# One unrolled stream of steps in place of a loop of passes with barriers

## The chip, the cores and the metric

The kernel runs on one core of a Trainium2 chip. The metric is the device time of one execution in microseconds (us), as the median of three runs. Five engines work side by side, each with its own list of instructions: PE does matrix products and transposes, DVE elementwise work, reductions, maxima and sums, ACT activation functions and copies, POOL here only issues gathers, and SP issues plain transfers. Engines meet through semaphores: an instruction adds to a counter when it is done, and another engine waits until the counter has reached a number. DMA queues move data between memory and the on-chip buffers.

## The reference

The input is `x` (64 graphs, 128 tokens, 128 numbers each) and an adjacency matrix per graph. Four layers run one after the other, each with a graph part and a feed-forward part, both on a layer-normalised input and both added back to `x`.

- Layer 0: a convolutional message-passing network with a gated recurrent unit, then a mixture of 8 experts.
- Layer 1: graph attention over neighbours, then a router with 6 experts.
- Layer 2: attention with a mask, then a product-key memory, which is what counts here:

```python
scores, idx = top_k(sim, 16)                      # per token, 8 heads, two halves of the key
score = scores[0][..., :, None] + scores[1][..., None, :]
final_scores, pk_idx = top_k(score, 16)           # 16 rows of the table per token and head
kv_scores = softmax(final_scores)
k = einsum('bnhk,bnhkd->bnhd', kv_scores, keys_table[ind])
v = einsum('bnhk,bnhkd->bnhd', kv_scores, values_table[ind])
out = softmax(causal(q @ k.T)) @ v @ Wo           # 128 tokens of one graph at a time
```

- Layer 3: a graph network that adds up neighbours, then a router with 8 experts.

So each token fetches 8 x 16 = 128 rows of a table (key and value side by side, 256 numbers). For one graph, a tile of 128 tokens, that is 128 gathers of 128 rows each; for the whole input it is 64 x 128 = 8192 gathers.

## The kernel before

Four graphs make a group (512 tokens, four tiles), and 16 groups make the input. A pass works on three groups at once. The front of group p goes through `l0gnn`, `l0ffn`, `l1gnn`, `l1ffn`, `l2gnn` and `search` (the layers up to the two 16-best lists of the memory). For group p-1, the middle, the table rows are gathered and summed and the attention of tiles 0 to 2 is done. For group p-2 the tail is done: the attention of its last tile, `l3gnn`, `l3route` and `l3experts`, and the result is stored. The order within a full pass is: attention of the last tile, `l0gnn`, `l0ffn` and `l1ffn` with the stages between, attention of tiles 0, 1 and 2 put between the later ones, then `l3route`, and at the end the experts of the tail beside the lookups of tiles 0 and 1 of the group in front ("early"). A lookup turns the 16-best lists of a tile into 128 row numbers per token (`idx_cur`) and 128 weights (`wgt_cur`). The lookups of tiles 2 and 3 ("late") run inside `l0ffn` and `l1ffn` of the next pass.

There are 18 passes: 0 and 1 as blocks of their own, 2 to 15 as the body of a hardware loop, 16 and 17 again as blocks. Each ends in a barrier of all engines that also clears every semaphore, so that each pass counts from zero. Before the barrier, `x_mid` is copied to `x_old`, `x_cur` to `x_mid`, the transposed adjacency likewise, and POOL waits for its last sum and resets the semaphores of its queue.

POOL (`gather_pool`, line 1113) issues 512 gathers per pass into a ring of 24 slots (line 1121). Before the first gather of tiles 2 and 3 it waits for that tile's row numbers, and before each gather that reuses a slot for the sum that read it. DVE (`sum_dve`, line 1128) multiplies each gathered slot by its weights and adds it up in `kv`: one sum per gather, the first of each head on line 1139, the other 15 on line 1142. `kv` holds two tiles, so the sums of a tile must wait until the attention of the tile two before has read it (`free`).

What sets the order on DVE is a running number of sums that are due. Stages call `fill(n)` between their own instructions; the number grows by `n * PACE` and the sums up to it are placed there:

```python
            due = [0.0]
            done = [0]
            def sums(upto):
                while done[0] < min(total, free[0] * PER_TILE, upto):
                    sum_dve(dve, done[0], tail)
                    done[0] += 1
                due[0] = max(due[0], done[0])
            def fill(n):
                due[0] += n * PACE
                sums(int(due[0]))
```

`PACE` is 0.8. `total` is 512 in passes that gather and 0 in the others. `due` and `done` are made anew in every pass, and each pass ends with `sums(total)`. The order is fixed when the program is built: an instruction of DVE that stands behind a sum runs behind it, whether or not the gather has landed.

Of the kernel before, what the change touches and what calls it, by code (L numbers as in the profile page):

```python
# [6 lines left out]
F32 = mybir.dt.float32  # L22
# [5 lines left out]
P = 128  # L28
# [3 lines left out]
GROUPS = B // GRAPHS  # L32
# [51 lines left out]
class Steps:  # L84


    def __init__(self, sem, names):
# [4 lines left out]
    def at(self, name, turn=0):  # L92

        return self.value[name] + turn * self.count


def build(nc, x_d, adj_d, table_d, wbig_d, cols_d, rows_d, b2_d, out_d):
# [3 lines left out]
    with ExitStack() as ctx:  # L101
# [39 lines left out]
        x_cur = sb("x_cur", [P, T])  # L141
        x_mid = sb("x_mid", [P, T])
        x_old = sb("x_old", [P, T])
        adj_row = sb("adj_row", [P, T])
        adjT = sb("adjT", [P, T])
        adjT_mid = sb("adjT_mid", [P, T])
        adjT_old = sb("adjT_old", [P, T])
        xn = sb("xn", [P, T])
        xnT = sb("xnT", [P, T])
        xnT_mid = sb("xnT_mid", [P, T])  # L150
# [5 lines left out]
        bn_st = sb("bn_st", [P, GRAPHS, 6])  # L156
        bn_mv = sb("bn_mv", [P, GRAPHS, 2])
        std = sb("std", [P, GRAPHS])
        rstd = sb("rstd", [P, GRAPHS])
        tmps = sb("tmps", [P, 7 * T])  # L160
        tmp = [tmps[:, k * T:(k + 1) * T] for k in range(7)]
        h1pad = sb("h1pad", [P, GRAPHS, P + 2 * PAD])

        sml = [sb(f"sml{k}", [P, GRAPHS, 8]) for k in range(5)]
        idx8 = sb("idx8", [P, GRAPHS, 8], U32)
        col4 = [sb(f"col4{k}", [P, GRAPHS]) for k in range(4)]
        expert_wT = sb("expert_wT", [8, T])

        coord, coord_sq, sq_row, coord_m2 = tmp[5][0:3, :], tmp[4][0:3, :], tmp[6][0:1, :], expert_wT[0:3, :]
# [8 lines left out]
        cand, code = (tmp[k][:, 0:HEADS * CAND].rearrange("p (h c) -> p h c", h=HEADS) for k in (4, 5))  # L178
        fscore, pos, posf, fidx = (tmp[6][:, k * PER_TILE:(k + 1) * PER_TILE].rearrange("p (h k) -> p h k", h=HEADS)
# [14 lines left out]
        xq_last = sb("xq_last", [P, P])  # L194

        ps = [ctx.enter_context(nc.psum_tensor(f"ps{k}", [P, 512], F32))[:] for k in range(8)]
# [4 lines left out]
        x_in = sem("x_in")  # L201
# [6 lines left out]

        def steps(stage, pe, act, dve):
            return tuple(Steps(sem(f"{stage}_{e}"), n) for e, n in (("pe", pe), ("act", act), ("dve", dve)))  # L210

        LN_P, LN_A, LN_D = ["xnT"], ["std", "xnT"], ["var", "xn"]
        G0 = steps("l0gnn", ["adjT", *LN_P, "h1", "s", "sq", "conv", "dist", "msg", "nmp", "gh", "r", "z", "gi", "o"],
                   ["adjT", *LN_A, "h1", "s", "sq", "xconv", "exp", "msg", "nmp", "r", "z", "n"],
                   [*LN_D, "s2", "conv", "A", "pre_n", "o", "x"])

# [50 lines left out]
        def x_of(e, experts):  # L267
# [3 lines left out]
        F0 = moe_steps("l0ffn", ["gate"], [], [], 8, 2, 2)  # L271
        F1 = moe_steps("l1ffn", ["rh", "gate"], ["rh", "exp", "exp2"], ["max", "gap"], 6, 1, 3)
        F3 = moe_steps("l3ffn", ["gate", "xn2T"], ["exp", "std2", "xn2T"], ["max", "var2", "xn2"], 8, 4, 2)
        G1 = steps("l1gnn", [*LN_P, "hT", "h", "hA", "e", "hp"], [*LN_A, "hT", "h", "hA", "exp", "hp", "coeff"],
                   [*LN_D, "e", "att", "logit", "x"])
        G2 = steps("l2gnn", [*LN_P, "v", "q", "k", "s", "pT", "oT", "y"], [*LN_A, "v", "q", "k", "exp", "pT", "oT"],
                   [*LN_D, "s", "p", "x"])
        blk = range(8)
        PK = steps("search", [*LN_P, *[n for b in blk for n in (("q", b), ("sim", b, 0), ("sim", b, 1))]],
                   [*LN_A, *[n for b in blk for n in (("q", b), ("sim", b))]],  # L280
                   [*LN_D, *[("top", b) for b in blk], "num"])

        EARLY = steps("early", [], ["w"], [(n, g) for g in (0, 1) for n in ("gap", "idx")])
        LATE = steps("late", [], [("w", 2), ("w", 3)], [(n, g) for g in (2, 3) for n in ("gap", "idx")])
        AT = steps("attend", ["q0", "q1", "k0", "k1", "s0", "s1", "pT0", "pT1", "o0", "o1", "y"],
                   ["q0", "q1", "k0", "k1", "e0", "e1", "pT0", "pT1", "o0", "o1"],
                   ["s0", "s1", "p0", "p1", "x"])
        G3 = steps("l3gnn", [*LN_P, "agg", "h0", "h1", "y"], [*LN_A, "h0", "h1"], [*LN_D, "h", "x"])

        def v4(ap):  # L290
            return ap.rearrange("p (g d) -> p g d", g=GRAPHS)
# [16 lines left out]


        def ln_dve(dve, ch, S, x, out, fill):  # L310
            Pe, A, D = S
            for g in range(GRAPHS):
                ins = nc.vector.bn_stats(bn_st[:, g, :], tok(x, g))  # L313
            ch.link(ins)
            for g in range(GRAPHS):
                ins = nc.vector.bn_aggr(bn_mv[:, g, :], bn_st[:, g, :])  # L316
            ins.then_inc(D.sem, 1)
            fill(4)
            dve.wait_ge(A.sem, A.at("std"))
            ch.link(nc.vector.reciprocal(rstd, std))  # L320
            for g in range(GRAPHS):
                ins = nc.vector.tensor_scalar(tok(out, g), tok(x, g), bn_mv[:, g, 0:1], rstd[:, g:g + 1],  # L322
                                              ALU.subtract, ALU.mult)
            ins.then_inc(D.sem, 1)
            dve.wait_ge(D.sem, D.at("xn"))

        def ln_act(act, S, var="var"):
            Pe, A, D = S
            act.wait_ge(D.sem, D.at(var))
            nc.scalar.activation(std, bn_mv[:, :, 1], ACT.Sqrt, bias=eps_col[:, 0:1]).then_inc(A.sem, 1)  # L330

        def xnT_act(act, S, to=xnT):
            Pe, A, D = S
            act.wait_ge(Pe.sem, Pe.at("xnT"))
            nc.scalar.copy(to, ps[0]).then_inc(A.sem, 1)  # L335

        def ln_pe(pe, S):
            Pe, A, D = S
            pe.wait_ge(D.sem, D.at("xn"))
            for g in range(GRAPHS):  # L340
                ins = nc.tensor.transpose(tok(ps[0], g), tok(xn, g), ident)  # L341
            ins.then_inc(Pe.sem, 1)
# [4 lines left out]
        def bias_row(out, row, n):  # L347

            return mm(out, ones[0:1, :], row.unsqueeze(1).to_broadcast([1, GRAPHS, n]), True, False)

        def chunk(ap, k, n=P):
            return ap[:, k * n:(k + 1) * n]

        def l0gnn_pe(pe):
            Pe, A, D = G0
            pe.wait_ge(adj_in, 16)
            for g in range(GRAPHS):  # L360
                ins = nc.tensor.transpose(tok(ps[1], g), tok(adj_row, g), ident)
# [8 lines left out]
            for k in range(TAPS):  # L370
                ins = mm(ps[2], chunk(W("c2"), k), h1pad[:, :, k:k + P], k == 0, k == TAPS - 1)
# [1171 lines left out]
```

## Time and profile before

| | us |
|---|---|
| three runs, lowest, median, highest | 11185.85, 11193.97, 11200.51 |
| profiled execution, its span | 11204.7 |
| POOL busy (8205 instructions) | 8131.5 (73%) |
| DVE busy | 7686.1 (69%) |
| PE busy | 5006.3 (45%) |
| ACT busy | 2342.3 (21%) |

The busy times are of the profiled execution, which took 11204.7 us by its span, 10.7 us over the median of the runs. An engine's busy time leaves out what it spends on waits, on branches and on issuing transfers; POOL's own row counts the gathers.

### The profile page before, as it was taken

How to read it: one execution, taken by the hardware profiler on the slowest of the kernel's cores; microseconds unless marked ns; L12 is line 12 of the kernel's file. 1: busy time of each engine (PE TensorE's matmuls, PEld its weight loads, DVE VectorE, ACT ScalarE, POOL GpSimd, SP SyncE). 2: the span in 40 equal slices, each digit the busy share in tenths (PEclk: the TensorE clock that was granted, in tenths of full speed). 3: DMA queues.
4: the chain of work that ended last, by engine and by line, in shares of the span. 5: the costliest groups of instructions: out<-in, count | busy, mean ns of one | idle time of the engine just before them, and what ended most of it. 6: DMA issues, size and time to landing. Idle time of an engine off the chain costs nothing. (4 is left out here: it accounts for less than half of the span.)

```text
span 11204.7 us, 94665 instructions
## 1 busy us (share of the span) xinstructions
PE 5006.3 (45%) x21440; PEld 3393.5 (30%) x21440; DVE 7686.1 (69%) x28314; ACT 2342.3 (21%) x4381; POOL 8131.5 (73%) x8205
## 2 busy tenths in 40 slices
PE   6432535354444435445354454535445364454206
PEld 3221323232333323323232333323323232233104
DVE  4775686766768676686766767676686766767634
ACT  2111212122222212212122222212222122222102
POOL 0577777777777777777777777777777777777774
PEclk7655666576666757667576666757666576666557
DMA  1233333333333333333333333333333333333332
GB/s 46 80 103 101 102 100 101 104 100 103 101 102 102 101 102 100 102 102 101 103 99 103 100 102 103 101 102 101 102 102 101 103 100 103 101 101 102 100 105 62
DMA packets 419804, 1106.17 MB, mean 99 GB/s; under 512 B 131897, under 2 KB 156609, under 8 KB 418754
## 3 DMA queue, kind: packets, MB, share of 16 engines
q0 software_dynamic: 393216, 1074.27, 33.1%
q1 hardware_dynamic: 25922, 24.91, 0.7%
q8 instruction: 188, 3.08, 0.1%
q14 instruction: 478, 3.92, 0.1%
HBM read 1094.46 MB, written 4.19 MB: 98 GB/s over the span
## 5 line engine op out<-in xcount | busy, mean ns | idle before, releaser
L1121 POOL DMA_INDIRECT ring<-in_table_dram,idx_cur x8192 | 8129.5, 992 | 2952.6 <-issue 2471.7
L1142 DVE SCALAR_TENSOR_TENSOR kv<-ring,wgt_cur,kv 128x256 f32<-128x256 f32 x7680 | 3493.6, 481 | 2511.7 <-DMA ring<-in_table_dram,idx_cur 2460.8
L345 PE MATMUL ps<-wbig,tmps 128*128 128x128 f32 (+1 forms) x8832 | 1277.9, 327 | 1023.0 <-ACT tmps L966 767.2
L345 PEld LDWEIGHTS ps<-wbig,tmps 128*128 128x128 f32 (+1 forms) x8832 | 1216.8, 237 | 1635.7 <-ACT tmps L966 948.6
L345 PE MATMUL ps<-xnT,wbig 128*128 128x512 f32 (+2 forms) x1248 | 922.0, 837 | 55.6 <-ACT xnT L335 43.2
L341 PE MATMUL ps<-ident,xn 128*128 128x128 f32 x512 | 142.2, 433 | 1249.1 <-DVE xn L322 1249.1
L526 ACT ACTIVATE tmps<-ps,cols 128x512 f32<-128x512 f32 x608 | 418.0, 687 | 1141.2 <-PE ps L345 1141.2
L345 PE MATMUL ps<-xnT_mid,wbig 128*128 128x128 f32 x768 | 174.5, 419 | 790.0 <-DVE place L1010 592.1
L1139 DVE TENSOR_SCALAR kv<-ring,wgt_cur 128x256 f32<-128x256 f32 x512 | 179.8, 356 | 447.1 <-DMA ring<-in_table_dram,idx_cur 431.5
L341 PEld LDWEIGHTS ps<-ident,xn 128*128 128x128 f32 x512 | 91.2, 216 | 1280.7 <-DVE xn L322 1276.5
L345 PE MATMUL ps<-at_k,wbig 128*128 128x512 f32 x512 | 318.0, 707 | 203.7 <-DVE at_k L548 203.7
L345 PEld LDWEIGHTS ps<-xnT_mid,wbig 128*128 128x128 f32 x768 | 163.2, 323 | 801.5 <-issue 786.4
L345 PE MATMUL ps<-xq_last,wbig 128*128 128x128 f32 x256 | 59.3, 425 | 722.5 <-issue 483.7
L971 ACT COPY simb<-ps 128x512 f32<-128x512 f32 x256 | 137.5, 589 | 1165.8 <-DVE place L1010 1104.0
L345 PE MATMUL ps<-tmps 128*128 128x128 f32 x1280 | 237.5, 348 | 286.8 <-DVE tmps L838 205.7
L1061 DVE TENSOR_TENSOR simb<-tmps 128x1600 f32<-128x1600 f32 (+1 forms) x192 | 327.8, 1707 | 2.3
L1197 ACT ACTIVATE at_q<-ps 128x512 f32<-128x512 f32 x64 | 38.2, 597 | 1381.8 <-PE ps L345 1381.8
L1064 DVE TENSOR_REDUCE tmps<-simb 128x32 f32<-128x1600 f32 (+1 forms) x192 | 326.5, 1701 | 0.2
L345 PE MATMUL ps<-at_q,wbig 128*128 128x512 f32 x512 | 302.2, 682 | 46.7 <-DVE at_q L548 46.6
L345 PEld LDWEIGHTS ps<-xnT,wbig 128*128 128x128 f32 (+2 forms) x1248 | 253.3, 246 | 225.5 <-issue 106.2
L345 PEld LDWEIGHTS ps<-tmps 128*128 128x128 f32 x1280 | 211.2, 252 | 345.5 <-DVE tmps L838 209.7
L345 PE MATMUL ps<-tmps,wbig 128*128 128x512 f32 x480 | 296.7, 729 | 14.6 <-DVE tmps L1272 14.6
(251 smaller groups left out, 9130.6 us busy)
## 6 DMA issues: line engine op xcount, KB each, us to landing
ring<-in_table_dram,idx_cur POOLq DMA_INDIRECT x8192, 2.8
wbig<-in_wbig_dram SPq DMA_DIRECT2D x1, 10027.0 KB, 29.4
x_cur<-in_x_dram SPq DMA_DIRECT2D x16, 256.0 KB, 3.8
adj_row<-in_adj_dram SPq DMA_DIRECT2D x16, 256.0 KB, 4.1
out_dram<-x_old SPq DMA_DIRECT2D x16, 256.0 KB, 3.0
wbig<-in_wbig_dram SPq DMA_DIRECT2D x1, 1793.5 KB
cols<-in_cols_dram SPq DMA_DIRECT2D x1, 202.5 KB
rows<-in_rows_dram SPq DMA_DIRECT2D x1, 2.6 KB
```

The lines of the kernel that those rows point to most:

```text
L341: ins = nc.tensor.transpose(tok(ps[0], g), tok(xn, g), ident)
L345: return nc.tensor.matmul(out, lhsT, rhs, start=start, stop=stop, skip_group_check=True)
L526: nc.scalar.activation(hidden[n % 3], ps[n % 2], ACT.Gelu, bias=C(bias, n)).then_inc(A.sem, 1)
L971: ins = nc.scalar.copy(simb[:, b % 2, 4 * hh:4 * hh + 4, :], v4(ps[2 + hh]))
L1061: ch.link(nc.vector.tensor_tensor(look, code[:, hs, 0:n].unsqueeze(2).to_broadcast(shape), posf[:, hs, ks].unsqueeze(3).to_broadcast(shape ...
L1064: ch.link(nc.vector.tensor_reduce(fidx[:, hs, ks], look, AXX, ALU.min, apply_absolute_value=True))
L1121: pool.indirect_dma_start(ring[:, n % RING, :], None, table_d, bass.IndirectOffsetOnAxis(idx_cur[:, c:c + 1], 0))\
L1139: nc.vector.tensor_scalar(acc, ring[:, n % RING, :], w, None, ALU.mult).then_inc(sums_done, 1)
L1142: nc.vector.scalar_tensor_tensor(acc, ring[:, n % RING, :], w, acc, ALU.mult, ALU.add)\
L1197: nc.scalar.mul(at_buf[f][0], ps[at_bank[f][0]], float(P) ** -0.5).then_inc(A.sem, 1)
```

## The change

The passes become one Python loop that is unrolled into a single block: one list of steps, `order`, for all 18 passes, in nearly the order from before (the attention of the last tile now stands behind `l0gnn`). There is one barrier, at the very end. Semaphores are never cleared; each stage of each group gets numbers that count on from the last (`base`). Buffers rotate: three of `x` and of the transposed adjacency, two of the queries' input, in place of the copies at the end of a pass. Signals are given per tile: a tile's gathers wait for the row numbers of that tile, its weights are normalised for one tile at a time, and a lookup waits for the sums of the tile whose slot it overwrites before it writes weights. POOL runs through all 8192 gathers in one loop and no longer resets its queue. On SP the load of the next group's `x` stands behind the store of the finished group.

```diff
     def __init__(self, sem, names, base):
         self.sem = sem
-        self.value = {n: k + 1 for k, n in enumerate(names)}
-        self.count = len(names)
+        self.value = {n: base + k + 1 for k, n in enumerate(names)}
...
+        x_bufs = [sb(f"x{k}", [P, T]) for k in range(3)]
+        adjT_bufs = [sb(f"adjT{k}", [P, T]) for k in range(3)]
+        xq_bufs = [sb(f"xq{k}", [P, T]) for k in range(2)]
...
         def lookup_dve(dve, ch, fill, t, between=lambda s: None):
...
+            if t >= GRAPHS:
+                dve.wait_ge(sums_done, (t - GRAPHS + 1) * PER_TILE)
...
-        def early_dve(dve, ch, fill, gather, tail):
-            Pe, A, D = PK
-            if gather:
-                dve.wait_ge(sums_done, 2 * PER_TILE)
...
         def gather_pool(pool):
-            for n in range(GRAPHS * PER_TILE):
+            for n in range(B * PER_TILE):
                 t, k, h = n // PER_TILE, n % PER_TILE // HEADS, n % HEADS
-                if n % PER_TILE == 0 and t >= 2:
-                    pool.wait_ge(LATE[2].sem, LATE[2].at(("idx", t)))
+                if n % PER_TILE == 0:
+                    pool.wait_ge(lookup[t][2].sem, lookup[t][2].at("idx"))
                 if n >= RING:
                     pool.wait_ge(sums_done, n - RING + 1)
...
-            pool.wait_ge(sums_done, GRAPHS * PER_TILE)
-            pool.dma_reset(range(ring_full[0].num, ring_full[-1].num + 1))
...
-                    due = [0.0]
-                    done = [0]
-                    free = [1 if tail else 2]
...
-                        while done[0] < min(total, free[0] * PER_TILE, upto):
-                            sum_dve(dve, done[0], tail)
...
-                    sums(total)
-                    if tail:
-                        dve.wait_ge(x_out, 16)
-                    if gather:
-                        ch.link(nc.vector.tensor_copy(x_old, x_mid))
-                    if front:
-                        nc.vector.tensor_copy(x_mid, x_cur)
-            nc.all_engine_barrier(sems_to_clear=all_sems)
-        one_pass(0, True, False, False)
-        one_pass(1, True, True, False)
-        with nc.Fori(2, GROUPS) as i:
-            one_pass(i, True, True, True)
...
+        order = [step for p in range(PASSES) for step in pass_of(p)]
...
+                for p in range(PASSES):
+                    if p < len(groups):
...
+                        sp.dma_start(v4(x_of_group(gr)), x_d[here].rearrange("g n d -> n g d"))\
+                            .then_inc(x_in[p % 3], 16)
+                        if p >= 1:
+                            last, name = END_OF[p - 1]["adj"]
+                            sp.wait_ge(last.sem, last.at(name))
...
+                    if p >= 2:
...
+                        last, name = END_OF[p - 2]["l3experts"]
+                        sp.wait_ge(last.sem, last.at(name))
+                        sp.dma_start(out_d[here].rearrange("g n d -> n g d"), v4(x_of_group(gr))).then_inc(x_out, 16)
+                        sp.wait_ge(x_out, 16 * (p - 1))
...
+                due, done, looked, attended = [0.0], [0], [0], [0]
+                def sums(upto):
+                    while done[0] < min(looked[0] * PER_TILE, (attended[0] + 2) * PER_TILE, upto):
+                        sum_dve(dve, done[0])
+                        done[0] += 1
+                    due[0] = max(due[0], done[0])
+                def fill(n):
+                    due[0] += n * PACE
+                    sums(int(due[0]))
+                for step in order:
+                    kind, what = step[:2]
+                    if kind == "attend":
+                        sums((what + 1) * PER_TILE)
+                        attend_dve(dve, ch, what, fill)
+                        attended[0] += 1
+                    elif kind == "late":
+                        lookup_dve(dve, ch, fill, what)
+                        weights_dve(dve, ch, what)
+                        looked[0] += 1
...
+        nc.all_engine_barrier()
```

Here is how the change moves sums on DVE, at three places. Sums are the rows `kv<-ring,wgt_cur`; a row with x14 stands for 14 of them in a row.

The first place is the first `l0gnn` that has gathers beside it (pass 1, on DVE). `bn_st`, `bn_mv` and `rstd` are the layer normalisation, `xn` its result, `expert_wT` and `tmps` the stage's own work. Before:

```order
L313 BN_STATS bn_st<-x_cur 128x6 x4
L316 BN_AGGR bn_mv<-bn_st 128x2 x4
L1139 TENSOR_SCALAR kv<-ring,wgt_cur 128x256 x3
L320 RECIPROCAL rstd<-std 128x4
L322 TENSOR_SCALAR xn<-x_cur,bn_mv,rstd 128x128 x4
L1139 TENSOR_SCALAR kv<-ring,wgt_cur 128x256 x5
L435 TENSOR_SCALAR expert_wT<-tmps 3x512
L436 TENSOR_TENSOR tmps<-tmps 3x512
L1142 SCALAR_TENSOR_TENSOR kv<-ring,wgt_cur,kv 128x256 x14
L439 SCALAR_TENSOR_TENSOR tmps<-ps,bn_scale,xnT 128x512
L1142 SCALAR_TENSOR_TENSOR kv<-ring,wgt_cur,kv 128x256 x7
```

The same place of the changed kernel:

```order
L439 BN_STATS bn_st<-x 128x6 x4
L442 BN_AGGR bn_mv<-bn_st 128x2 x4
L1194 TENSOR_SCALAR kv<-ring,wgt_cur 128x256 x8
L1197 SCALAR_TENSOR_TENSOR kv<-ring,wgt_cur,kv 128x256 x120
L1194 TENSOR_SCALAR kv<-ring,wgt_cur 128x256 x8
L1197 SCALAR_TENSOR_TENSOR kv<-ring,wgt_cur,kv 128x256 x120
L446 RECIPROCAL rstd<-std 128x4
L448 TENSOR_SCALAR xn<-x,bn_mv,rstd 128x128 x4
L552 TENSOR_SCALAR expert_wT<-tmps 3x512
L553 TENSOR_TENSOR tmps<-tmps 3x512
L556 SCALAR_TENSOR_TENSOR tmps<-ps,bn_scale,xnT 128x512
```

Before, 3 sums stood ahead of the reciprocal and the others were spread over the stage; now 256 sums, those of two tiles, stand ahead of it, and the rest of the stage has none.

The second place is the start of `search` on DVE: in the loop's body before, in pass 2 now. `score`, `simb` and `place` belong to the 16-best lists. Before:

```order
L313 BN_STATS bn_st<-x_cur 128x6 x4
L316 BN_AGGR bn_mv<-bn_st 128x2 x4
L1142 SCALAR_TENSOR_TENSOR kv<-ring,wgt_cur,kv 128x256 x3
L320 RECIPROCAL rstd<-std 128x4
L322 TENSOR_SCALAR xn<-x_cur,bn_mv,rstd 128x128 x4
L1142 SCALAR_TENSOR_TENSOR kv<-ring,wgt_cur,kv 128x256 x7
L996 MAX score<-simb 128x8 x8
L999 MATCH_REPLACE tmps<-score,simb 128x128 x8
L1142 SCALAR_TENSOR_TENSOR kv<-ring,wgt_cur,kv 128x256 x4
```

In the changed kernel:

```order
L439 BN_STATS bn_st<-x 128x6 x4
L442 BN_AGGR bn_mv<-bn_st 128x2 x4
L1194 TENSOR_SCALAR kv<-ring,wgt_cur 128x256 x8
L1197 SCALAR_TENSOR_TENSOR kv<-ring,wgt_cur,kv 128x256 x119
L446 RECIPROCAL rstd<-std 128x4
L448 TENSOR_SCALAR xn<-x,bn_mv,rstd 128x128 x4
L1197 SCALAR_TENSOR_TENSOR kv<-ring,wgt_cur,kv 128x256
L1101 MAX score<-simb 128x8 x8
L1104 MATCH_REPLACE tmps<-score,simb 128x128 x8
L1108 MAX score<-tmps 128x8 x8
L1112 MAX_INDEX place<-score,simb 128x8 x8
```

All 128 sums of the group's last tile now stand in the first rows of `search`, and none follows in it.

The third place is inside `search` of pass 6 of the changed kernel, on DVE:

```order
L1197 SCALAR_TENSOR_TENSOR kv<-ring,wgt_cur,kv 128x256 x2
L1101 MAX score<-simb 128x8 x8
L1104 MATCH_REPLACE tmps<-score,simb 128x128 x8
L1197 SCALAR_TENSOR_TENSOR kv<-ring,wgt_cur,kv 128x256 x4
L1108 MAX score<-tmps 128x8 x8
L1112 MAX_INDEX place<-score,simb 128x8 x8
L1115 MAX_INDEX place<-score,tmps 128x8 x8
L1101 MAX score<-simb 128x8 x8
L1104 MATCH_REPLACE tmps<-score,simb 128x128 x8
```

Four passes later, sums are again spread over the first part of `search`; the last of the tile is the x4 row, and behind it the stage goes on without sums.

## Rows read from the trace of the kernel before

**Rows 1.** The page, busy time of each engine, its share, its instructions.

```profile
PE 5006.3 (45%) x21440; PEld 3393.5 (30%) x21440; DVE 7686.1 (69%) x28314; ACT 2342.3 (21%) x4381; POOL 8131.5 (73%) x8205
```

**Rows 2.** The page, costliest groups: count, busy, mean ns, idle before and its releaser.

```profile
L1121 POOL DMA_INDIRECT ring<-in_table_dram,idx_cur x8192 | 8129.5, 992 | 2952.6 <-issue 2471.7
...
L1142 DVE SCALAR_TENSOR_TENSOR kv<-ring,wgt_cur,kv 128x256 f32<-128x256 f32 x7680 | 3493.6, 481 | 2511.7 <-DMA ring<-in_table_dram,idx_cur 2460.8
```

**Rows 3.** Waits of POOL: waited for, us in total, times, longest.

```profile
POOL ring L1121 <- issue: 2471.7, 6614, 341.9
POOL ring L1121 <- DVE kv L1142: 475.3, 1560, 0.3
```

**Rows 4.** Timeline (start, us, engine, operation, idle before), first gather, one boundary.

```profile
344.62 1.10 POOL L1121 DMA_INDIRECT ring<-in_table_dram,idx_cur  x1 [341.88 <-issue]
...
1675.38 0.95 POOL L1121 DMA_INDIRECT ring<-in_table_dram,idx_cur  x1 [0.30 <-issue]
...
1678.15 0.48 DVE L1142 SCALAR_TENSOR_TENSOR kv<-ring,wgt_cur,kv 128x256 f32<-128x256 f32 x1 [0.74 <-DMA ring<-in_table_dram,idx_cur]
...
1684.57 0.94 POOL L1121 DMA_INDIRECT ring<-in_table_dram,idx_cur  x1 [8.24 <-issue]
```

**Rows 5.** Timeline of DVE in pass 0: where each stage starts.

```profile
15.00 0.87 DVE L313 BATCH_NORM_STATS2 bn_st<-x_cur 128x6 f32<-128x128 f32 x4 [4.18 <-DMA x_cur<-in_x_dram]
...
67.04 0.87 DVE L313 BATCH_NORM_STATS2 bn_st<-x_cur 128x6 f32<-128x128 f32 x4
...
112.77 0.87 DVE L313 BATCH_NORM_STATS2 bn_st<-x_cur 128x6 f32<-128x128 f32 x4
...
142.69 0.87 DVE L313 BATCH_NORM_STATS2 bn_st<-x_cur 128x6 f32<-128x128 f32 x4
...
182.79 0.87 DVE L313 BATCH_NORM_STATS2 bn_st<-x_cur 128x6 f32<-128x128 f32 x4
...
210.59 0.87 DVE L313 BATCH_NORM_STATS2 bn_st<-x_cur 128x6 f32<-128x128 f32 x4
...
299.51 0.43 DVE L1087 CAST place<-place 128x512 f32<-128x512 uint32 x1
...
320.54 0.29 DVE L1067 TENSOR_TENSOR idx_cur<-tmps,head_base 128x128 uint32<-128x128 f32 x1
```

**Rows 6.** Timeline of the end: the last gather, then the last group's tail.

```profile
11083.88 0.95 POOL L1121 DMA_INDIRECT ring<-in_table_dram,idx_cur  x1 [0.30 <-issue]
...
11088.80 3.75 PE L345 MATMUL ps<-xq_last,wbig 128*128 128x128 f32 x16 [57.11 <-PEq L1470]
...
11107.17 0.87 DVE L313 BATCH_NORM_STATS2 bn_st<-x_old 128x6 f32<-128x128 f32 x4
...
11123.35 0.87 DVE L313 BATCH_NORM_STATS2 bn_st<-x_old 128x6 f32<-128x128 f32 x4
...
11141.86 0.69 DVE L533 TENSOR_TENSOR x_old<-x_old,ps 128x512 f32<-128x512 f32 x1 [1.97 <-PE ps L345]
...
11151.68 1.12 DVE L537 SCALAR_TENSOR_TENSOR x_old<-ps,sml,x_old 128x128 f32<-128x128 f32 x4 [9.13 <-PE ps L345]
...
11158.68 1.12 DVE L537 SCALAR_TENSOR_TENSOR x_old<-ps,sml,x_old 128x128 f32<-128x128 f32 x4 [5.42 <-PE ps L345]
```

**Rows 7.** The page, DMA issues: line, count, KB each, median us to landing.

```profile
x_cur<-in_x_dram SPq DMA_DIRECT2D x16, 256.0 KB, 3.8
...
out_dram<-x_old SPq DMA_DIRECT2D x16, 256.0 KB, 3.0
```

**Rows 8.** Timeline: a gather beside six sums in a row.

```profile
1267.15 2.46 DVE L1142 SCALAR_TENSOR_TENSOR kv<-ring,wgt_cur,kv 128x256 f32<-128x256 f32 x6
...
1267.91 0.94 POOL L1121 DMA_INDIRECT ring<-in_table_dram,idx_cur  x1 [0.30 <-DVE kv L1142]
```

**Rows 9.** Windows in pass 0: stretch, length, busy (count) by engine, granted clock.

```profile
11.00:67.00 56.00, 41.12 (x112) 19.34 (x112) 9.21 (x23) 11.84 (x16) 0.00 (x0) 0.90 0.48 193
300.00:343.00 43.00, 0.00 (x0) 0.00 (x0) 41.84 (x189) 1.44 (x3) 0.00 (x0) 0.50 0.00 0
```

More of the change, by code:

```diff
@@ L269, in x_of, with x_of_group, adjT_of_group, xq_of_group @@
             return ("x", e) if e < experts - 1 else "x"
[L271 to L288, printed above, removed]
+        lookup = [steps("lookup", [], ["w"], ["gap", "idx"]) for _ in range(B)]
+        attend = [steps("attend", ["q0", "q1", "k0", "k1", "s0", "s1", "pT0", "pT1", "o0", "o1", "y"],
+                        ["q0", "q1", "k0", "k1", "e0", "e1", "pT0", "pT1", "o0", "o1"],
+                        ["s0", "s1", "p0", "p1", "x"]) for _ in range(B)]
+        groups = [Group(n, sum(SIZES[:n]), size) for n, size in enumerate(SIZES)]
+        def x_of_group(gr):
+            return x_bufs[gr.number % 3][:, 0:gr.size * P]
+        def adjT_of_group(gr):
+            return adjT_bufs[gr.number % 3][:, 0:gr.size * P]
+        def xq_of_group(gr):
+            return xq_bufs[gr.number % 2][:, 0:gr.size * P]
         def v4(ap):
-            return ap.rearrange("p (g d) -> p g d", g=GRAPHS)
+            return ap.rearrange("p (g d) -> p g d", d=P)
         def tok(ap, g):
@@ L305, in link @@
                 self.eng.wait_ge(self.sem, self.n)
[L310 to L342, printed above, removed]
@@ L1472, in build, with pass_of, turn @@
-        one_pass(0, True, False, False)
-        one_pass(1, True, True, False)
-        with nc.Fori(2, GROUPS) as i:
-            one_pass(i, True, True, True)
-        one_pass(GROUPS, False, True, True)
-        one_pass(GROUPS + 1, False, False, True)
+        ENGINES = [stages_of(gr) for gr in groups]
+        PE_OF, ACT_OF, DVE_OF, END_OF = ([e[k] for e in ENGINES] for k in range(4))
+        PASSES = len(groups) + 2
+        def pass_of(p):
+            cur = groups[p] if p < len(groups) else None
+            mid = groups[p - 1] if 1 <= p <= len(groups) else None
+            old = groups[p - 2] if p >= 2 else None
+            turns = [("attend", t) for t in mid.tiles[:-1]] if mid else []
+            late = list(mid.tiles[2:]) if mid else []
+            def turn(k):
+                return turns[k:k + 1]
+            out = []
+            out += [("l0gnn", cur)] if cur else []
+            out += [("attend", old.tiles[-1])] if old else []
+            out += [("l0ffn", cur, late[0] if late else None)] if cur else [("late", t) for t in late]
+            out += [("l1gnn", cur)] if cur else []
+            out += turn(0)
+            out += [("l1ffn", cur, late[1] if late[1:] else None), ("l2gnn", cur)] if cur else []
+            out += [("l3gnn", old)] if old else []
+            out += turn(1)
+            out += [("search", cur)] if cur else []
+            out += turn(2)
+            out += [("l3route", old)] if old else []
+            out += [("early", cur, old)] if cur else [("l3experts", old)]
+            return out
@@ new lines, in build, with end_of @@
+        order = [step for p in range(PASSES) for step in pass_of(p)]
+        def end_of(step):
+            kind, what = step[:2]
+            if kind == "attend":
+                return [(attend[what][2], "x")]
+            if kind == "late":
+                return [(lookup[what][2], "idx")]
+            if kind == "early":
+                out = [(lookup[what.tiles[:2][-1]][2], "idx")]
+                return out + ([END_OF[step[2].number]["l3experts"]] if step[2] else [])
+            if kind == "l3route":
+                return []
+            return [END_OF[what.number][kind]]
```

1685 lines of the change are left out of this document (862 added, 823 removed).

## The prediction

> **What bounds the kernel now.** I read the page's busy shares first: DVE 69%, POOL 73%, and no engine is full [rows 1]. The costliest group is the gather: 8192 of them, 8,129.5 us busy, with 2,952.6 us of idle in front [rows 2]. The list of POOL's waits shows what that idle is: 475.3 us is put down to sums in 1,560 pieces of at most 0.3 us, and 2,471.7 us to nothing but issue, with one piece of 341.9 [rows 3]. So POOL hardly ever waits for DVE: it goes from one gather to the next with a regular gap of 0.30 to 0.31 us (I use 0.305). The timeline shows the two exceptions [rows 4]: the first gather starts at 344.62, and at a pass boundary 8.24 us pass instead of 0.30. There are 15 boundaries between gathering passes; all their excess together is 2,952.6 - 341.9 - 8,191 x 0.305 = 112.4 us. The kernel is POOL's stream: 344.6 + (8,129.5 + 8,191 x 0.305 = 10,627.8) + 112.4 + a tail of 119.9 from the last gather's end at 11,084.83 [rows 6] to the span's end, 11,204.7. DVE's 2,511.7 us ahead of sums [rows 2] is waiting for gathers, and PE has slack.
>
> **What the change takes away.** The 112.4 us at boundaries go. The first tile's row numbers are written at 320.83 in pass 0 [rows 5], so gathers start near 321 rather than 344.6. The copies (0.9 us a pass on DVE), the weights normalised per tile (about 1 us a pass), POOL's queue reset (inside the 8 us) and the lookup's new wait for old sums (satisfied three tiles earlier) I cost at nothing: DVE has a third of its time free, and without that cover they would cost 2 us a pass. In the tail the barrier goes and the queries of the last tile need not wait: 4 us less, 116.
>
> **What it moves.** The running number `due` is made once for the whole stream. Summing the arguments of `fill` over the stages gives 373 units in pass 0, when nothing can be summed: 0.8 x 373 = 298 sums due ahead. Pass 1 has 541 units, 433 sums due against 512 wanted; a later pass 616 units, 493 against 512. The surplus is 298 + 433 - 512 = 219 after pass 1 and shrinks by 19.2 a pass, until pass 12. While it lasts, the first `fill` that may sum a tile sums it whole, as the order shows: runs of 128 sums, then stages with none. That breaks POOL's stream in two ways. Row numbers of the next tile are written only when every earlier gather has been summed, so POOL runs dry; and when it gets a new tile, nobody sums it until the next allowed `fill`, so POOL fills its 24 slots (24 x 1.25 = 30.0 us) and waits. Behind a run of sums on DVE stand the reciprocal and the normalisation; PE's transposes and ACT wait for these, so nothing else goes on beside the run either.
>
> Stage lengths without sums, from the starts in pass 0 [rows 5]: `l0gnn` 52.0 (15.00 to 67.04), `l0ffn` 45.7, `l1gnn` 29.9, `l1ffn` 40.1, `l2gnn` 27.8, `search` 88.9 (210.59 to 299.51), first lookup 21.3. From the tail [rows 6]: attention 18.4 (11,088.80 to 11,107.17), `l3gnn` 16.2, `l3route` 18.5, first expert 9.8 later and then 7.0 each, so four experts, beside which a lookup is spread, end 18.5 + 9.8 + 3 x 7.0 + 1.1 = 50.4 after the route's start, row numbers at 50.8. The first `fill` comes 1.3 into a stage, the last sum ends 2.3 after the last gather (1,676.33 to 1,678.63 [rows 4]). POOL's waits in a pass then are:
>
> - a, sums of the group's second tile: `l0gnn` 50.7 + attention 18.4 + 1.3 - 30 = 40.4. Whole in passes 2 to 6, then 38 and 15: 255.
> - b, row numbers of tile 2, at the end of `l0ffn`: 45.7 - 1.3 + 0.3 + 2.3 = 47.0. In pass 1 `l0gnn` stands ahead as well: 99.0. Whole in 2 to 4, then 25 and 5: 270.
> - c, sums of tile 2: 29.9 + 18.4 + 1.3 - 30 = 19.6, six times: 118.
> - d, row numbers of tile 3, in `l1ffn`: 40.1 - 1.3 + 0.3 + 2.3 = 41.4, plus the part of the lookup (about 20) that doesn't fit beside the stage, between 0 and 20; I take 10. 51.4 twice, then 31 and 11: 145.
> - e, sums of tile 3: 27.8 + 16.2 + 18.4 + 1.3 - 30 = 33.7; 17.5 in pass 1, three whole, then 30 and 15: 164.
> - f, row numbers of the next group's first tile: 88.9 - 1.3 + 18.4 + 50.8 + 2.3 = 159.1, and 129.6 in pass 1, which has no tail. Each pass 19.2 more sums, 24 of the search's 124 units, stay inside it: 17.2 us less a pass. Ten passes, 10 x 159.1 - 45 x 17.2 = 817, and 129.6: 947.
> - g, sums of that tile: four experts 28, then store and load of `x`, 3.0 + 3.8 [rows 7], + 1.3 - 30 = 6.1, nine times: 55.
>
> Together 1,953 (passes in which a wait is only partly left are taken from where the runs end in the order). Against this, gathers that have no DVE work beside them should take 0.945 and not the mean of 992 ns [rows 2, 4]: over all 8,192 that would be 385 us, bounds 0 to 144 for the third or so that run alone; I take 70.
>
> **The sum.** First gather 321 + stream 10,628 + waits 1,953 - 70 + tail 116 = 12,948 for an execution like the profiled one. That one is 11,204.7 against a median of 11,193.97, so I take 11 off: 12,937 us, 15.6% slower.
>
> Does a run of sums itself slow the gathers? Beside six sums in a row from 1,267.15 a gather took 0.94, the same as alone [rows 4, 8]. The Trainium skill, "SBUF — State Buffer", section "Who interferes with whom", says that a VectorE instruction with two SBUF inputs contends with a GpSimd instruction that reads SBUF. A sum has two, so by that rule the runs would lock gathers out; this row disagrees, and I leave it as rival B.
>
> **Rivals.**
>
> A, the other side: POOL never runs dry. What decides is whether the row numbers of a tile are written while POOL still has more than a ring of gathers left. Then 321 + 10,628 + 116 - 11 = 11,054, 1.2% faster than now. For it speaks that all that stops POOL now is the boundary [rows 4]; against it the order, where 128 or 256 sums stand ahead of each lookup until about pass 10. Chance 5%.
>
> B, each wait ends with 24 landed gathers to be summed, 6 sums in 2.46 us [rows 8], so 9.8 us, in which POOL would be locked out. About 28 of the waits (a, c, e, g) end so: 28 x 9.8 = 274, 13,211 in all. Against it the undisturbed 0.94. Chance 8%.
>
> C, PE is cold in the stages after a run. In pass 0 PE was granted 0.90 of its clock while it worked (11 to 67) and 0.50, the lower level, where it had no matmul (300 to 343) [rows 9]. If stages take 10% longer, waits grow by 195: 13,132. For it: during a run of 160 us PE does nothing. Against it: the stage lengths of pass 0 begin cold themselves. The Trainium skill, "TensorE: Matmul & The Clock Gate", section "What's actually happening", calls the throttled state the default, which activity releases; the two windows agree. Chance 8%.
>
> D, the ring's waits (a, c, e, g, 592) don't arise, because sums come in time: 12,345. The order puts the sums of those tiles behind whole stages, so 4%.
>
> The forecast has 75%.
>
> **Range.** Low: f with lookups that hide 11 a pass (-110), d without its 10 (-30), g nothing (-55), relief 144 instead of 70 (-74): 12,668. High: relief nothing (+70), d at 20 (+30) and C (+195): 13,232, which also takes in B. I say 12,660 to 13,240; A and D lie outside, 9%, and some of my own sum. A measurement of this kernel can tell about 0.2% from no change. Faster comes from A alone, 4%; the same 1%, if A's gain is lost in small waits; slower 95%.
>
> **What would show it.** POOL's idle ahead of gathers grows by about 1,840 (1,953 in, 112 out). Gaps of 130 to 160 us stand before the first gather of tiles 4, 8 and 12, and shrink by some 17 a pass. Passes take 970 to 1,015 us early and 660 or so from pass 12 on. PE and ACT stand still during runs of 128 sums. If passes are equally long from 2 to 16, or the gaps before first tiles are under 30 us, the forecast is wrong; if the waits are there and a gather takes more than 1 us in them, it is B.

## The result, and the profile after

The changed kernel takes 12,982.72 us (median of 4 runs, 12,967.19 to 12,989.45), against 11,197.24 us for the kernel before: 1.160 times as long, with a 95% interval from 1.158 to 1.161. The forecast was 12,937 us in a range of 12,660 to 13,240.

The page after has these lines for what [rows 1, 2] showed of before; an engine's line is busy time, share of the span and instructions, a group's is count, busy, mean ns, idle before it and what ended most of it:

```profile
PE 4930.2 (38%) x21440; PEld 3352.1 (26%) x21440; DVE 7765.7 (60%) x28330; ACT 2328.2 (18%) x4347; POOL 8167.2 (63%) x8205
...
L1180 POOL DMA_INDIRECT ring<-in_table_dram,idx_cur x8192 | 8165.2, 997 | 4700.4 <-issue 2134.4
L1197 DVE SCALAR_TENSOR_TENSOR kv<-ring,wgt_cur,kv 128x256 f32<-128x256 f32 x7680 | 3526.1, 481 | 3362.7 <-DMA ring<-in_table_dram,idx_cur 3328.7
```

No engine works much longer than before: DVE is busy for 80 us more and POOL for 36 us more, the others somewhat less. Every engine's share has fallen because the span is 1,779 us longer. POOL's idle time ahead of gathers has gone from 2,952.6 to 4,700.4 us. The list of POOL's waits says for what (waited for, us in total, times, longest):

```profile
POOL ring L1180 <- issue: 2134.4, 7006, 0.3
POOL ring L1180 <- DVE idx_cur L377: 1654.5, 21, 316.4
POOL ring L1180 <- DVE kv L1194: 585.4, 95, 43.5
POOL ring L1180 <- DVE kv L1197: 326.0, 1070, 0.3
```

Before, the row numbers did not appear in this list at all [rows 3]. Now they end 21 waits: the start (316.4) and 20 others, 1,338 us together. The first sums of a tile (L1194) end another 585 us, at most 43.5 each. POOL's timeline shows the single waits (start, length, operation, idle before it and what ended it):

```profile
319.10 1.14 POOL L1180 DMA_INDIRECT ring<-in_table_dram,idx_cur  x1 [316.37 <-DVE idx_cur L377]
...
740.64 0.94 POOL L1180 DMA_INDIRECT ring<-in_table_dram,idx_cur  x1 [98.21 <-DVE idx_cur L377]
...
790.62 1.07 POOL L1180 DMA_INDIRECT ring<-in_table_dram,idx_cur  x1 [19.41 <-DVE kv L1194]
...
976.46 0.94 POOL L1180 DMA_INDIRECT ring<-in_table_dram,idx_cur  x1 [50.76 <-DVE idx_cur L377]
...
1289.80 0.95 POOL L1180 DMA_INDIRECT ring<-in_table_dram,idx_cur  x1 [129.50 <-DVE idx_cur L377]
...
1525.52 1.07 POOL L1180 DMA_INDIRECT ring<-in_table_dram,idx_cur  x1 [41.94 <-DVE kv L1194]
...
2301.47 1.03 POOL L1180 DMA_INDIRECT ring<-in_table_dram,idx_cur  x1 [159.09 <-DVE idx_cur L377]
...
3281.66 1.03 POOL L1180 DMA_INDIRECT ring<-in_table_dram,idx_cur  x1 [137.84 <-DVE idx_cur L377]
...
8879.83 1.03 POOL L1180 DMA_INDIRECT ring<-in_table_dram,idx_cur  x1 [15.20 <-DVE idx_cur L377]
...
12867.36 0.95 POOL L1180 DMA_INDIRECT ring<-in_table_dram,idx_cur  x1 [0.30 <-issue]
```

The first of these rows answers to the 344.62 of [rows 4]. The wait before the first tile of a group is 129.5 at tile 4, in a pass that has no tail yet, and 159.1 at tile 8; from there it falls from pass to pass (137.8 at tile 12) until the last of them, 15.2 at tile 40. The last gather ends at 12,868.3, 115.3 us before the span's end at 12,983.6. In place of the boundary of about 8 us there is no gap over 0.31 us between late groups.

What the other engines do meanwhile is shown by two windows of pass 2 to 3: first POOL's wait of 159 us, then a run of 128 sums (stretch, length, busy with count for PE, PEld, DVE, ACT and POOL, granted clock of PE, DMA share, GB/s):

```profile
2142.00:2301.00 159.00, 84.47 (x431) 59.61 (x432) 120.96 (x700) 42.52 (x78) 0.38 (x1) 0.68 0.01 2
2346.00:2490.00 144.00, 13.33 (x24) 4.52 (x25) 50.68 (x107) 2.61 (x4) 108.97 (x116) 0.52 0.36 104
```

Either POOL works or the stages do, where before they worked side by side. In the first stretch POOL has one instruction; in the second PE has 24, all near its end. The first of them waited this long for the normalised input, which stands behind the run on DVE:

```profile
2474.10 1.12 PE L467 MATMUL ps<-ident,xn 128*128 128x128 f32 x4 [137.61 <-DVE xn L448]
```

### The profile page after: what moved, and what is told of

It is laid out like the page before. It is cut to its first block and busy times, and to the rows that moved or that the text cites. A ratio compares the mean times of both kernels' runs of the same rounds, so it can differ in the third digit from the quotient of the medians.

```text
span 12983.6 us, 94173 instructions
## 1 busy us (share of the span) xinstructions
PE 4930.2 (38%) x21440; PEld 3352.1 (26%) x21440; DVE 7765.7 (60%) x28330; ACT 2328.2 (18%) x4347; POOL 8167.2 (63%) x8205
## 5 line engine op out<-in xcount | busy, mean ns | idle before, releaser
L1180 POOL DMA_INDIRECT ring<-in_table_dram,idx_cur x8192 | 8165.2, 997 | 4700.4 <-issue 2134.4
L301 PE MATMUL ps<-xq,wbig 128*128 128x128 f32 (+1 forms) x1280 | 474.2, 544 | 787.9 <-DVE place L1115 515.2
L301 PE MATMUL ps<-xnT,wbig 128*128 128x512 f32 (+2 forms) x992 | 681.6, 785 | 44.8 <-ACT xnT L461 32.4
L461 ACT COPY xnT<-ps 128x512 f32<-128x512 f32 x96 | 56.2, 585 | 3104.5 <-PE ps L467 3104.5
L654 DVE SCALAR_TENSOR_TENSOR x<-ps,sml,x 128x128 f32<-128x128 f32 x1408 | 395.9, 344 | 246.0 <-PE ps L301 234.6
L301 PEld LDWEIGHTS ps<-xq,wbig 128*128 128x128 f32 x1280 | 274.9, 314 | 835.8 <-DVE place L1115 519.6
L301 PE MATMUL ps<-at_k,wbig 128*128 128x512 f32 x512 | 279.5, 629 | 64.4 <-DVE at_k L665 64.4
L1115 DVE FIND_INDEX8 place<-score,tmps 128x8 uint32<-128x128 f32 x1024 | 269.9, 284 | 0.0
L1112 DVE FIND_INDEX8 place<-score,simb 128x8 uint32<-128x128 f32 x1024 | 269.9, 285 | 0.0
```

The lines of the kernel that those rows point to most:

```text
L654: ins = nc.vector.scalar_tensor_tensor(tok(x, g), tok(ps[2 + e % 2], g), sml[4][:, g, e:e + 1], tok(x, g), ALU.mult, ALU.add)
L1112: nc.vector.max_index(place[:, g, p, h, 0:8], score[:, g, p, h, 0:8], src[:, u, :])
L1115: ins = nc.vector.max_index(place[:, g, p, h, 8:16], score[:, g, p, h, 8:16], simr[:, u, :])
L1180: pool.indirect_dma_start(ring[:, n % RING, :], None, table_d, bass.IndirectOffsetOnAxis(lookup_slot(idx_cur, t)[:, c:c + 1], 0))\
```

## The experiments

The theory under test (S) is the prediction's: `due` runs 298 sums ahead in pass 0, where there is nothing to sum, is never cut back, and so puts sums in whole runs ahead of the stages for ten passes. The rivals were that a signal per tile makes POOL wait whatever `due` is (R1), and that something else of the unrolled stream costs the time (R2).

**Cutting due back.** One line more in the changed kernel:

```diff
                 for step in order:
                     kind, what = step[:2]
+                    if kind == "l0gnn":
+                        due[0] = float(done[0])
```

> The changed kernel with one line more: at the start of each pass's l0gnn, due is set back to the number of sums already placed. Theory S (the loss is the surplus of due carried over from the pass without gathers): POOL's waits at tiles and after 24 gathers go, 1,903 us in the changed kernel; what is left is first gather 319 + gathers 8,130 to 8,165 + gaps 2,481 + tail 115 = 11,045 to 11,080 us, 1.0 to 1.3% below the kernel before. Rival R1 (a signal per tile makes POOL wait for the row numbers whatever due is): gaps of 30 us or more stay before most of the 60 tiles that are not the first, over 12,500 us. Rival R2 (something else of the unrolled stream costs the time, such as fetching its instructions or the order on SP): within 100 us of 12,983.

Measured: 11,086.98 us (median of 4 runs), 7 over the top of what was expected, and 0.990 of the kernel before (0.989 to 0.992). POOL's waits:

```profile
POOL ring L1180 <- issue: 1974.9, 6482, 0.3
POOL ring L1180 <- DVE kv L1197: 508.8, 1670, 0.3
POOL ring L1180 <- DVE idx_cur L377: 318.6, 1, 318.6
POOL ring L1180 <- DVE kv L1194: 11.9, 39, 0.3
```

But for the start, no wait is longer than 0.3 us. Signals, buffers, the order on SP and the length of the program are those of the changed kernel, so R1 and R2 fall. This is also rival A of the prediction made real: with `due` mended, the change is worth 1%, nearly what A had priced (11,054).

**The surplus in the kernel before.** The kernel before, with its barriers and its loop, and `due` starting at 200 in the loop's passes:

```diff
-                    due = [0.0]
+                    due = [200.0 if front and gather and tail else 0.0]
```

> The kernel before, with barriers, loop and pass ends as they are, and one number changed: in the passes of the loop due starts at 200 in place of 0. Theory S: runs of 128 sums appear in all 14 passes of the loop; replaying the order with the stage lengths of pass 0 gives passes of about 1,007 us in place of 673, so about 11,200 + 14 x 333 = 15,870 us (range 15,300 to 16,300). Rivals R1 and R2 (the stream itself or its signals cost the time): this kernel has neither, so it stays within 2% of 11,200.

Measured: 15,389.65 us in one run, inside the expected range. A number that only sets the order makes the kernel before 37% slower, in all 14 passes, since here the surplus comes back in each. POOL's waits are of the changed kernel's kinds:

```profile
POOL ring L1121 <- issue: 5115.3, 7676, 341.1
POOL ring L1121 <- DVE idx_cur L1067: 1283.3, 28, 58.8
POOL ring L1121 <- DVE kv L1139: 767.5, 87, 36.4
```

Each boundary takes some 174 us now, and the trace files that under "issue", since the barrier stands between; the row for the first of them:

```profile
1984.00 0.94 POOL L1121 DMA_INDIRECT ring<-in_table_dram,idx_cur  x1 [173.54 <-issue]
```

The single value expected was 480 us higher. Part of it is that gathers took 7,978.1 us in place of 8,129.5; the rest, some 23 us a pass, I have not followed up.

**Another pace.** `PACE = 0.72` in place of 0.8 in the changed kernel, nothing else.

> The changed kernel with PACE 0.72 in place of 0.8, nothing else. Theory S: surplus after pass 1 is 0.72 x (373 + 541) - 512 = 146 and falls by 512 - 0.72 x 616 = 68 a pass, so it is gone in pass 4 and not in pass 13; waits only at the first dozen tiles, some 430 to 500 us in place of 1,903: about 11,500 us (11,400 to 11,650). Rivals R1 and R2: 12,983 within 150 us, as the number of waits per tile and the stream stay.

Measured: 11,556.0 us in one run, inside the expected range. POOL's waits for row numbers and for the first sums of a tile:

```profile
POOL ring L1180 <- DVE idx_cur L377: 636.4, 5, 316.7
...
POOL ring L1180 <- DVE kv L1194: 123.8, 88, 43.3
```

Row numbers end five waits in place of 21. Behind the start, the first two are as in the changed kernel (98.2 at tile 2, 50.9 at tile 3); the next are shorter, 115.3 for 129.5 at tile 4 and 55.1 for 159.1 at tile 8, and there is none behind it. Waits over 1 us come to 418 us where 1,903 stood. The shorter the surplus lasts, the smaller the loss.

**Half a ring.** `RING = 12` in place of 24 in the changed kernel.

> The changed kernel with a ring of 12 slots in place of 24. Ring theory (terms a, c, e and g of the sum: POOL stops when its ring is full, until a stage lets DVE sum): POOL leads by 12 x 1.25 = 15 us in place of 30, so each of about 30 such waits grows by 15 us, those after 24 gathers now stand after 12: +450 to +510, 13,430 to 13,490 us; the waits for row numbers stay at about 1,335 us without the first. If the waits after 24 gathers come from something else, their length stays and the time is within 100 us of 12,983. Lock theory (a run of landed sums holds one gather till the run ends): the 29 gathers of 4.8 to 7.1 us shorten to 1 to 3 us, as the run is half as long.

Measured: 13,314.67 us in one run, 115 under the expected range. The waits that the ring ends grew as expected, by 510 us (585.4 to 1,095.7), and those for row numbers did not change:

```profile
POOL ring L1180 <- DVE idx_cur L377: 1655.1, 21, 314.8
POOL ring L1180 <- DVE kv L1194: 1095.7, 105, 59.0
```

But the gathers themselves took 7,988.9 us in place of 8,165.2, which the sum had left at 8,165. The expectation of the lock theory stood beside it without being put into that sum: 30 gathers of the changed kernel take 4.8 us or more, one does here. That makes 135 of the 176 us. So the miss points to a cost of a run of landed sums to POOL, which the experiment that breaks up the runs takes up.

**Cutting back once.** `due` is set back only at the start of pass 1:

```diff
+                    if kind == "l0gnn" and what.number == 1:
+                        due[0] = float(done[0])
```

> The changed kernel with due set back once only, at the start of pass 1, after the pass that has no gathers. Theory S in its narrow form (the surplus arises in pass 0 alone, 298 sums; every later pass adds 0.8 x 616 = 493 against 512 and can build none): the same as with the cut in every pass, 11,087 us within 0.3%, and no wait of POOL over 1 us. Rival (surplus also builds up within later passes, while a tile may not be summed yet): waits at some tiles stay, 11,130 us or more.

Measured: 11,095.19 us in one run, and no wait over 0.32 us behind the start. The whole loss comes out of pass 0.

**Runs of sums broken up.** The lock was rival B of the prediction, so it gets an experiment of its own. Behind every fourth sum stands a reduction that nobody reads:

```diff
+        pause = sb("pause", [P, 32])
...
                     .then_inc(sums_done, 1)
+                if n % 4 == 3:
+                    nc.vector.tensor_reduce(pause[:, n // 4 % 32:n // 4 % 32 + 1], ones[:, 0:64], AXX, ALU.add)
```

> The changed kernel, with its runs of sums, and a short reduction over one tensor (128 x 64) on DVE behind every fourth sum; it adds work whose result nobody reads. Lock theory, first form (a gather held beside a run of sums gets in as soon as DVE runs an instruction with one tensor input): the 29 gathers of 4.8 to 7.1 us fall to 1 to 3 us; the runs of 24 landed sums grow by some 6 x 0.13 us; the gathers' busy time falls by 100 to 150 us, to about 8,030 to 8,070, total 12,860 to 12,930 us. Second form (the gather is held until DVE stands idle): the 29 gathers stay at 4.8 us or more and become about 0.5 us longer, total 12,980 to 13,040.

In the changed kernel, a run of landed sums and the gathers beside it look like this on the timeline (engine, operation, count, idle before):

```profile
2335.76 2.30 DVE L1194 TENSOR_SCALAR kv<-ring,wgt_cur 128x256 f32<-128x256 f32 x8
2336.36 1.07 POOL L1180 DMA_INDIRECT ring<-in_table_dram,idx_cur  x1 [1.70 <-DVE kv L1194]
2337.73 0.95 POOL L1180 DMA_INDIRECT ring<-in_table_dram,idx_cur  x1 [0.30 <-DVE kv L1194]
2337.98 7.99 DVE L1197 SCALAR_TENSOR_TENSOR kv<-ring,wgt_cur,kv 128x256 f32<-128x256 f32 x20
2338.98 1.08 POOL L1180 DMA_INDIRECT ring<-in_table_dram,idx_cur  x1 [0.30 <-DVE kv L1197]
2340.37 1.27 POOL L1180 DMA_INDIRECT ring<-in_table_dram,idx_cur  x1 [0.30 <-DVE kv L1197]
2341.95 4.85 POOL L1180 DMA_INDIRECT ring<-in_table_dram,idx_cur  x1 [0.30 <-DVE kv L1197]
```

Some gathers slip through in 0.95 to 1.27 us, and then one is held until the run is over: the run ends at 2,345.97, the gather at 2,346.80. With the reductions, a stretch of a run reads:

```profile
2330.49 1.66 DVE L1198 SCALAR_TENSOR_TENSOR kv<-ring,wgt_cur,kv 128x256 f32<-128x256 f32 x4
2331.56 1.41 POOL L1181 DMA_INDIRECT ring<-in_table_dram,idx_cur  x1 [0.30 <-DVE kv L1198]
2332.07 0.21 DVE L1201 TENSOR_REDUCE pause<-ones 128x1 f32<-128x64 f32 x1
2332.20 1.66 DVE L1198 SCALAR_TENSOR_TENSOR kv<-ring,wgt_cur,kv 128x256 f32<-128x256 f32 x4
```

The gather that starts at 2,331.56 ends at 2,332.97, 0.8 us after the fourth sum, though the next four sums run by then. No gather takes 4.8 us any more. The gathers' busy time is 8,085.7 us, 79 less where 100 to 150 less was expected: the 139 us of the long ones are gone, but gathers of 1 to 2.6 us cost 63 us more, since several gathers of a run are now held for a short while. The total is 12,907.09 us in one run, 76 less and inside the expected range, with 1,920 reductions more on DVE. Of the two forms of the lock theory the first holds.

Might any change of instruction on DVE let a gather in, whatever its inputs? The kernel with `due` cut back speaks against it. There a gather met a product of two tensors (L553) and nine sums behind it:

```profile
1644.10 0.42 DVE L552 TENSOR_SCALAR expert_wT<-tmps 3x512 f32<-3x512 f32 x1 [3.97 <-ACT tmps L528]
1644.21 5.29 POOL L1180 DMA_INDIRECT ring<-in_table_dram,idx_cur  x1 [0.30 <-issue]
1644.44 0.67 DVE L553 TENSOR_TENSOR tmps<-tmps 3x512 f32<-3x512 f32 x1
1645.05 3.63 DVE L1197 SCALAR_TENSOR_TENSOR kv<-ring,wgt_cur,kv 128x256 f32<-128x256 f32 x9
```

The change from the product to the sums did not end the hold; the gather ended at 1,649.50, again 0.8 us after the last of the sums.

**Smaller groups at the ends.** With `due` cut back, what is left beside POOL's stream is the start and the tail:

```diff
-SIZES = [GRAPHS] * (B // GRAPHS)
+SIZES = [2, 3, 3] + [GRAPHS] * 13 + [2, 2]
```

> The changed kernel with due cut back in every pass, and groups of 2, 3, 3, then 13 times 4, then 2 and 2 graphs in place of 16 times 4. Theory S leaves a kernel that is POOL's stream (gathers and gaps about 10,645 us), a start of 321 us and a tail of 118 us; smaller first and last groups shorten the latter two. A pass 0 of two graphs should need about 200 us (150 to 260) in place of 321, a tail of two graphs 85 to 100. Row numbers of the first tiles may come late in passes 2 and 3, 0 to 80 us. Together 10,930 to 11,030 us, under the 11,087 of the cut alone. Rival: the small groups starve POOL by more than they save at the ends, over 11,087 us.

Measured: 11,159.65 us, 0.996 of the kernel before (0.9945 to 0.9974), and slower than the cut alone. The rival was right. The start went as expected, 200.0 us, and the tail of 78.4 us was shorter than the 85 to 100 expected, but row numbers came late behind small groups:

```profile
200.03 1.14 POOL L1180 DMA_INDIRECT ring<-in_table_dram,idx_cur  x1 [197.30 <-DVE idx_cur L377]
...
591.07 0.94 POOL L1180 DMA_INDIRECT ring<-in_table_dram,idx_cur  x1 [49.34 <-DVE idx_cur L377]
...
10756.33 1.03 POOL L1180 DMA_INDIRECT ring<-in_table_dram,idx_cur  x1 [79.18 <-DVE idx_cur L377]
```

A pass over a group of two gives POOL only 256 gathers, about 330 us, and the pass of stages beside it is longer. The waits over 0.6 us come to 213 us behind the start, where 0 to 80 was expected. The 79.18 at the end I had not priced at all.

**Three graphs first, one last.** `SIZES = [3] + [GRAPHS] * 15 + [1]`, with `due` cut back as before, so that only one short gathering pass stands beside a long front.

> The changed kernel with due cut back in every pass and groups of 3, 15 times 4, and 1 graphs. A start of three graphs should take about 260 us in place of 321 (two took 200), a tail of one graph 55 to 75 in place of 118 (two took 78). Row numbers of the second group's first tile may be 0 to 35 us late in pass 1, as POOL has 384 gathers there and not 512; the last group's are early, as the pass before it has four tiles to gather. 11,087 - 60 - 50 + 20 = about 11,000 us (10,970 to 11,050). Rival (as with 2, 3, 3 and 2, 2): what the ends save is lost again in waits for row numbers, 11,070 us or more.

Measured: 11,002.03 us, 0.983 of the kernel before (0.9815 to 0.9842). The value expected was about 11,000. First gather at 259.6, one wait of 16.3 at the second group's first tile, another of 4.8 inside the first group, and a tail of 56.1 us.

**The two-tensor subtractions in halves.** As the kernel just shown, with the lookup's subtraction and reduction each done in two halves of the heads:

```diff
-                ch.link(nc.vector.tensor_tensor(look, code[:, hs, 0:n].unsqueeze(2).to_broadcast(shape),
-                                                posf[:, hs, ks].unsqueeze(3).to_broadcast(shape), ALU.subtract))
...
+                for u in range(2):
+                    hu = slice(hs.start + u * m, hs.start + (u + 1) * m)
+                    lu = look[:, u * m:(u + 1) * m]
...
+                    ch.link(nc.vector.tensor_tensor(lu, code[:, hu, 0:n].unsqueeze(2).to_broadcast(shape),
+                                                    posf[:, hu, ks].unsqueeze(3).to_broadcast(shape), ALU.subtract))
...
```

> As the kernel with groups of 3, 15 times 4 and 1, but each of the lookup's three subtractions over two tensors (1.7 us) and the reduction behind it are done in two halves. In the kernel with the cut alone 176 gathers beside these subtractions ran 167 us over 0.945 each. Contention theory (a gather is held until the subtraction beside it ends): halves hold it half as long, 60 to 100 us less in the gathers' busy time and in the total than the kernel it is compared with. Rival (the number of gathers held doubles): no change, within 25 us.

Measured: 10,957.01 us, 0.979 of the kernel before (0.978 to 0.980), 45 us less than with whole subtractions: less than the 60 to 100 expected, more than the 25 of the rival. Its gathers:

```profile
L1184 POOL DMA_INDIRECT ring<-in_table_dram,idx_cur x8192 | 8120.9, 991 | 2769.9 <-issue 2000.1
```

That is 48 us less than the 8,168.6 of the kernel just before. Counted over the gathers of more than 1 us by the DVE instruction that overlaps them most, those beside the subtractions lost 59 us (165 to 107), as the theory has it, and those beside sums gained 28. Why those gained is open. This is the fastest kernel of the study.

## Why the prediction was right, and where it was off

**What bounds the kernel.** POOL's stream, then and now. The profiled execution after adds up like the one before: first gather 319.1, gathers 8,165.2, regular gaps 2,480.5, waits over 1 us 1,903.5, tail 115.3, together 12,983.6.

**What it takes away.** The boundaries are gone, the first gather starts at 319.1 (321 predicted), the tail is 115.3 (116). The cut shows the gain by itself: 11,085.3 against 11,204.7 by spans, a start 23 us earlier, 115 us of boundaries gone, a tail 4 shorter, and 23 us more in the gathers; 13 of them take 4.8 us or more there, 54 us in all over 0.945 each.

**The seven waits.** By the gaps of POOL's timeline, over all passes: a 266 (255 predicted), b 270 (270), c 123 (118), d 149 (145), e 164 (164), f 919 (947), g 13 (55). In f the first full wait was 159.1 us, the very number of the sum, and the decline 15 to 21 a pass where 17.2 was taken; I counted one pass more than there was, which is worth 4 us. g is the term that was most off for its size: 6.1 us each was predicted and about 1.4 measured. The first 24 gathers of such a tile run beside a lookup on DVE, and at tile 8 three of them take some 2 us, each held by a subtraction; one of them:

```profile
2317.21 1.82 DVE L371 TENSOR_TENSOR simb<-tmps 128x1600 f32<-128x1600 f32 x1
2317.78 2.07 POOL L1180 DMA_INDIRECT ring<-in_table_dram,idx_cur  x1 [0.30 <-issue]
```

POOL needed 33 us for the 24 and not the 30 of the sum, and the row at 2,336.36 waited only 1.70. That explains 3 of the 4.7 us; the rest stays open.

**The relief.** The step that failed is the one for the gathers without DVE work beside them: -70 was taken, bounds 0 to -144, and the gathers became 36 us longer (8,129.5 to 8,165.2). It was two things, not one. The gathers outside the runs did get shorter: those of up to 2.6 us lose 63 us against before, those of 2.6 to 4.8 us another 41. But 30 gathers of 4.8 to 7.1 us came, 139 us over 0.945 each, where the kernel before has none. Of these, 29 come within five gathers behind a wait for a full ring, beside a run of sums. That is rival B's mechanism.

So B was not a rival to the forecast but a part of it, and its price of 274 was double what the held gathers cost. My row against it, a gather of 0.94 beside six sums [rows 8], was one of those that slip through; from one gather that was not held I read that none is. The Trainium skill, "SBUF — State Buffer", section "Who interferes with whom", says that a VectorE instruction with two SBUF inputs contends with a GpSimd instruction that reads SBUF. The runs agree with it better than with that row: gathers were held beside sums (4.85 us at 2,341.95) and beside the subtractions (2.07 us at 2,317.78), both with two tensors as input, and got in at a reduction over one.

**The other rivals.** A became real when `due` was cut. C did not show: PE's granted clock fell to 0.52 in the run of sums, near its lower level as in [rows 9], but the waits are no longer than from the stages of pass 0. The same stage, `search`, tells why; the first row is that of pass 0 before, the second the 89 us behind a run of sums after, nearly all of them of the same stage:

```profile
211.00:300.00 89.00, 29.80 (x148) 16.95 (x148) 79.83 (x526) 14.95 (x27) 0.00 (x0) 0.62 0.00 1
2142.00:2231.00 89.00, 30.07 (x150) 17.42 (x151) 79.56 (x520) 13.37 (x25) 0.38 (x1) 0.60 0.01 3
```

The clock that pass 0 had there was 0.62, so the lengths that the sum used had this clock in them already.

D fell: the waits that the sums end (585 us by POOL's list) are there, and grew by 510 with half the ring.

**The sum.** 12,948 was predicted for a profiled execution, 12,983.6 came: +106 from the gathers, -50 from the waits, -18 from the regular gaps, which are fewer as each long wait takes the place of one, and -3 from the ends. That the sum came within 36 us is in part luck: the error of the gathers was three times as large, and the others pointed the other way. The 11 us taken off for the median were not wanted, as this profiled execution lay 3 us from its median.

**What was to be seen.** POOL's idle ahead of gathers grew by 1,748, where 1,840 was said. Measured at L552 of `l0gnn`, passes 2 to 5 take 1,017, 980, 941 and 897 us, where 970 to 1,015 was said for the early ones: the first two come out, the next fall faster. From pass 10 on they take 643 to 655, where 660 or so from pass 12 was said. Single gathers beside the runs took more than 1 us, the sign that was named for B. PE stands still during the runs.

## What to carry to other kernels

A number that paces one engine's work against another's needs its bounds looked at whenever its scope changes: reset in every pass it was harmless, kept for the whole stream it carried 298 units out of a pass in which it had nothing to pace. Before a barrier is taken out, ask what else it reset besides the semaphores; here one line gave back the whole loss, and the streaming was then worth its 1%. To price a change like this, read the new order for runs of one kind of instruction, and add up stage lengths from a stretch of the trace in which the stages run alone.

## What the runs showed of the hardware that I had not expected

A gather on POOL that meets a run of sums on DVE can be held for the rest of the run: it took 4.85 us beside the last 11 of a run of 20, and up to 7.1 us beside 16 sums, and ended 0.8 us after the last of them. Not every gather beside a run is held: in the rows above three gathers passed within 1.3 us before the fourth was held. An instruction of 0.2 us with one input tensor behind every fourth sum lets it in; going from one instruction with two input tensors to another, as at 1,645.05, did not. What decides whether a gather slips through I have not found.

What stands in a row on DVE can be made shorter: halving the ring, and so the runs, took 176 us off the gathers, 135 of them from those of 4.8 us and more, and halving the 1.7 us subtractions took 48.
